# Key units of the first batch in earlier steps, and separate loads of up- and down-weights in a cross-attention and mixture-of-experts kernel

## What was changed

The six key units of batch 0 stand in the first three steps, two in each; the variance unit goes from step 6 to step 4, the multiplication of the first half of the keys of batch 0 from behind the steps into step 8, and the four early units of batch 1 stand in steps 5 to 8. Half of the context of batch 0 is issued from ScalarE's queue, behind the first of three parts of x. In the routed part up- and down-weights have semaphores of their own. Up-weights of groups 6 and 7 are issued when the up-products of groups 0 and 1 are done, and the down-weights behind them when the down-products are.

```diff
     WO_LOADS, X_LOADS = 12 * 16, 16
     X_PARTS = ((0, 7), (7, NT))
 
-    def load_y(self, sp, a, b):
-
-
-        for dq in range(4):
+    def load_y(self, sp, a, b, blocks=range(4)):
+
+
+        for dq in blocks:
             y, src = self.y[32 * dq:32 * dq + 32], a["ctx"][b, :, 32 * dq:32 * dq + 32]
             sp.dma_start(y[:, 0:KB_MAIN, :], src[0:32 * KB_MAIN].rearrange("(j k) d -> k j d", k=32)).then_inc(self.y_loaded, 16)
             sp.dma_start(y[0:MAIN - 32 * KB_MAIN, KB_MAIN, :], src[32 * KB_MAIN:MAIN]).then_inc(self.y_loaded, 16)
...
         D_RING, K_RING = WideRing(2), KeyRing(1)
         X_LOADS = ((0, 4), (4, 9), (9, NT))
         N_KEYS_LOADED, N_QUERIES_LOADED, N_VALUES_LOADED = 7, 4, 3
-        FIRST_KEYS = ((-3, 0, 0), (-3, 0, 1), (-3, 0, 2), (-3, 1, 0), (-2, 1, 1), (-2, 1, 2),
-                      (-2, 0, 0), (-2, 0, 1), (-2, 0, 2), (-2, 1, 0))
-        VAR_STEP = 6
+        FIRST_KEYS = (((-3, 0, 0), (-3, 0, 1)), ((-3, 0, 2), (-3, 1, 0)), ((-2, 1, 1), (-2, 1, 2)), (), (),
+                      ((-2, 0, 0),), ((-2, 0, 1),), ((-2, 0, 2),), ((-2, 1, 0),), ())
+        VAR_STEP, PRODUCT_STEP = 4, 8
         N_ZEROED, N_V_ZEROED = 5, 4
 
         def wait_unit(engine, unit, p):
...
                 sp.dma_start(qp.bk_cols[:, k, :], a[name][0, :].rearrange("(g p) -> p g", p=128),
                              allow_slow_non_contiguous=True).then_inc(keys_loaded, 16)
             sp.wait_ge(zeroed, 1)
-            sh.load_y(sp, a, 0)
+            sh.load_y(sp, a, 0, range(2))
             for k, name in enumerate(("Wk", "Wv")):
                 half(sh.wv[0], name, k, 1).then_inc(values_loaded, 16)
             sp.dma_start(sh.wv[1][:], a["Wkv_dca"][:, D:2 * D]).then_inc(values_loaded, 16)
...
                 pe.matmul(ps, qp.q_mat[:, md, :], qp.pairs[p], start=True, stop=True).then_inc(q_full, 1)
 
             def prepare(s):
-                b, g, c = FIRST_KEYS[s]
-                if s == VAR_STEP:
-                    unit_var(At(-2))
-                unit_k(At(b), g, c)
                 if qp.has(s):
                     pe.wait_ge(x_normed, s + 1)
                     turn_part("T", s, qp.pairs[s])
+                if s == VAR_STEP:
+                    unit_var(At(-2))
+                for b, g, c in FIRST_KEYS[s][0:1]:
+                    unit_k(At(b), g, c)
                 if qp.has(s - 3):
                     for md in range(2):
                         queries_part(s - 3, md)
                 if qp.has(s - 1):
                     project_part(s - 1)
+                for b, g, c in FIRST_KEYS[s][1:2]:
+                    unit_k(At(b), g, c)
                 if s == 1:
                     place_value_bias()
                 if qp.has(s - 2):
...
             x_rows = a["x"].rearrange("b s d -> (b s) d").rearrange("(n p) d -> p n d", p=128)
             for i, (n0, n1) in enumerate(X_LOADS):
                 act.dma_start(qp.x[:, n0:n1], x_rows[:, n0:n1]).then_inc(x_loaded[i], 16)
+                if i == 0:
+                    act.wait_ge(zeroed, 1)
+                    sh.load_y(act, a, 0, range(2, 4))
             act.dma_start(qp.wq, a["Wq"].rearrange("(c k) (h d) -> k c h d", k=128, d=HD)).then_inc(queries_loaded, 16)
             act.dma_start(qp.bq.rearrange("p h d -> p (h d)"), a["bq_rows"]).then_inc(queries_loaded, 16)
             act.dma_start(qp.ln_cols[:, 0:6], a["ln_cols"]).then_inc(queries_loaded, 16)
...
                 return qp.ps(wait_unit(act, unit, p)), q_free[qp.place(unit, p)[0]]
 
             def prepare(s):
-                b, g, c = FIRST_KEYS[s]
-                ev_k(At(b), g, c)
                 if qp.has(s):
                     ps, free = take_bank("T", s)
                     act.activation(qp.xnT[:, :, qp.tokens(s)], ps.rearrange("p (g t) -> p g t", g=G), ACT.Copy).then_inc(free, 1)
+                for b, g, c in FIRST_KEYS[s][0:1]:
+                    ev_k(At(b), g, c)
                 if qp.has(s - 3):
                     ps, free = take_bank("M1", s - 3)
                     act.activation(sh.qt[:, G:2 * G, qp.tokens(s - 3)], ps.rearrange("p (g t) -> p g t", g=G), ACT.Copy).then_inc(free, 1)
                 if qp.has(s - 1):
                     wait_taken(act, "P", s - 1)
                     act.activation(qp.squares[s - 1].rearrange("p (n d) -> p n d", n=2), qp.x[:, 2 * (s - 1):2 * s], ACT.Square).then_inc(q_squared, 1)
+                for b, g, c in FIRST_KEYS[s][1:2]:
+                    ev_k(At(b), g, c)
                 if s == VAR_STEP:
                     rstd_start(At(-2))
                 if qp.has(s - 2):
...
                     add_bias(1)
 
             def prepare(s):
-                b, g, c = FIRST_KEYS[s]
                 if s == VAR_STEP:
                     square_r0(At(0))
-                squares(At(b), g, c)
+                for b, g, c in FIRST_KEYS[s]:
+                    squares(At(b), g, c)
                 if qp.has(s - 1):
                     pool.wait_ge(q_rstd, s)
                     rows = slice(2 * (s - 1), 2 * s)
...
                     dve.tensor_copy(sh.qt[:, 0:G, qp.tokens(s - 3)], qp.ps(bank).rearrange("p (g t) -> p g t", g=G)).then_inc(q_free[bank], 1)
                 if s == VAR_STEP + 1:
                     newton_step(At(0))
+                if s == PRODUCT_STEP:
+                    normalise(At(0), 0)
                 if qp.has(s - 1):
                     bank = wait_unit(dve, "P", s - 1)
                     dve.tensor_tensor(qp.x[:, 2 * (s - 1):2 * s], qp.ps(bank).rearrange("p (n d) -> p n d", n=2),
...
                 norm_part(p)
             for s in range(qp.STEPS):
                 prepare(s)
-            normalise(At(0), 0)
             dve.wait_ge(q_full, len(qp.units))
             for t in v:
                 dve.memset(t[:, KT - 1], 0.0).then_inc(v_zeroed, 1)
...
         self.iota = env.iota
         self.w_up = [sb(f"w_up{i}", [128, 2, 4, 2 * F])[:] for i in range(W_BUFS)]
         self.w_down = [sb(f"w_down{i}", [FH, 2, 4, D]) for i in range(W_BUFS)]
-        self.loaded = loaded
-
-    def load(self, queue, a, q):
+        self.up_loaded, self.down_loaded = loaded
+
+    def load_up(self, queue, a, q):
         i, experts = q % len(self.w_up), slice(4 * q, 4 * q + 4)
         for c in range(2):
             for k, name in enumerate(("Wg", "Wu")):
                 queue.dma_start(self.w_up[i][:, c, :, k * F:(k + 1) * F],
-                                a[name][experts, c * 128:(c + 1) * 128, :].rearrange("e k f -> k e f")).then_inc(self.loaded[i], 16)
+                                a[name][experts, c * 128:(c + 1) * 128, :].rearrange("e k f -> k e f")).then_inc(self.up_loaded[i], 16)
+
+    def load_down(self, queue, a, q):
+        i, experts = q % len(self.w_up), slice(4 * q, 4 * q + 4)
+        for c in range(2):
             queue.dma_start(self.w_down[i][:, c],
-                            a["Wd"][experts, c * FH:(c + 1) * FH, :].rearrange("e f n -> f e n")).then_inc(self.loaded[i], 16)
+                            a["Wd"][experts, c * FH:(c + 1) * FH, :].rearrange("e f n -> f e n")).then_inc(self.down_loaded[i], 16)
 
 
 W_BUFS = 4
-LOADS = 6 * 16
+UP_LOADS, DOWN_LOADS = 4 * 16, 2 * 16
 
 
 def shared_expert(env, sh):
...
             ):
                 sp.dma_start(dst, src).then_inc(loaded, 16)
             for q in range(W_BUFS):
-                sh.load(sp, a, q)
+                sh.load_up(sp, a, q)
+                sh.load_down(sp, a, q)
 
         @block.gpsimd
         def _(pool):
...
         sh.w_up += [env.h.rearrange("p n d -> p (n d)")[:, 0:16 * F].rearrange("p (c e f) -> p c e f", c=2, e=4),
                     env.ctxT[:].rearrange("p g t -> p (g t)")[:, 0:16 * F].rearrange("p (c e f) -> p c e f", c=2, e=4)]
         sh.w_down += [sb(f"w_down{i}", [FH, 2, 4, D]) for i in (4, 5)]
-        sh.loaded += [sem("group_loaded4"), sem("group_loaded5")]
+        sh.up_loaded += [sem("up_loaded4"), sem("up_loaded5")]
+        sh.down_loaded += [sem("down_loaded4"), sem("down_loaded5")]
         gather = ctx.enter_context(nc.psum_tensor("gather", [128, 2, E * CAP], F32))
         up_ps_flat = ctx.enter_context(nc.psum_tensor("up_ps", [128, 512], F32))
         up_ps = [up_ps_flat[:], gather[:, 0, 0:512]]
...
         @block.sync
         def _(sp):
             sp.dma_start(own[:].rearrange("p q e -> p (q e)"), a["own"]).then_inc(loaded, 16)
-            sh.load(sp, a, 4)
+            sh.load_up(sp, a, 4)
+            sh.load_down(sp, a, 4)
+            for q in range(len(sh.w_up), QN):
+                sp.wait_ge(up_done, q - len(sh.w_up) + 1)
+                sh.load_up(sp, a, q)
             for q in range(len(sh.w_up), QN):
                 sp.wait_ge(down_done, q - len(sh.w_up) + 1)
-                sh.load(sp, a, q)
+                sh.load_down(sp, a, q)
             for n in range(NT):
                 sp.wait_ge(out_ready, n + 1)
                 sp.dma_start(x_out[:, n], x[:, n]).then_inc(stored, 16)
...
 
```

(8 more changed lines are left out.)

## The computation

```python
def _L0_xattn_ref(x, y, ...):                 # x: 32 x 56 x 256, y (context): 32 x 1500 x 128; 16 heads of 16
    y_dca, y_main = y[:, -16:, :], y[:, :-16, :]
    kv_dca = (y_dca @ Wkv_dca + bkv_dca).reshape(b, 16, 2, H, HD)
    k_dca, v_dca = _ln(kv_dca[:, :, 0], kn_dca_w, kn_dca_b), kv_dca[:, :, 1]
    q = _ln((x @ Wq + bq).reshape(b, s1, H, HD), qn_w, qn_b)
    kv = jnp.concatenate([y_main @ Wk + bk, y_main @ Wv + bv], axis=-1).reshape(b, s2, H, 2 * HD)
    k, v = _ln(kv[..., :HD], kn_w, kn_b), kv[..., HD:]
    ctx = _attn(q, k, v) + _attn(q, k_dca, v_dca)      # softmax(q k^T / 4) v, each by itself
    return ctx @ Wo + bo

def _L0_ffn_ref(x, ...):                       # 1792 tokens, 32 experts, top 4, at most 32 tokens an expert
    probs = softmax(x @ Wr); topw, topi = top_k(probs, 4); topw /= sum(topw)
    shared = silu(x @ Wsg) * (x @ Wsu) @ Wsd * sigmoid(x @ Wse)
    xe = (tokens gathered to their expert's 32 slots)
    g, u = silu(einsum('ech,ehf->ecf', xe, Wg)), einsum('ech,ehf->ecf', xe, Wu)      # f = 176
    ye = einsum('ecf,efh->ech', g * u, Wd)
    return shared + (ye scattered back to the tokens, by their weights)

x = x + _L0_xattn_ref(_layernorm(x), ctx_1024, ...)
x = x + _L0_ffn_ref(_layernorm(x), ...)
```

## The kernel as it stood

| what | value |
| --- | --- |
| median of 3 runs | 1426.29 us (1426.01 to 1434.4) |
| the profiled execution's own time | 1428.98 us |
| its span | 1427.2 us |
| TensorE busy | 1370.6 us (96%) |
| VectorE, ScalarE, GpSimd busy | 60%, 51%, 36% |
| mean granted TensorE clock | 0.969 |
| moved by DMA | 104.85 MB, mean 73 GB/s |

### Profiler output for the unedited kernel

How to read it: one execution, slowest core, us unless ns; L and a number is a source line. 1 busy time by engine, 2 the same in 40 slices (tenths; PEclk the granted TensorE clock), 3 DMA queues, 4 the chain that set the end, 5 groups by cost and what they waited for, 6 DMA issues and landing times. The chain is left out here.

```text
span 1427.2 us, 65277 instructions
## 1 busy us (share of the span) xinstructions
PE 1370.6 (96%) x29884; PEld 931.3 (65%) x29887; DVE 850.4 (60%) x1405; ACT 722.6 (51%) x1098; POOL 510.6 (36%) x674
## 2 busy tenths in 40 slices
PE   4899999999999999999999999999999898999979
PEld 2526667667676667666766676766776677456438
DVE  6556766766666666776666667666676404611531
ACT  2525666656665666666655666666665423210013
POOL 2334444444444444444444444444443222000000
PEclk9979999999999999999999999999999957999989
DMA  6133333333333333333333333333322109100441
GB/s 132 30 77 93 68 69 68 69 76 77 74 69 70 76 83 81 74 68 69 68 69 74 78 74 69 70 73 82 78 58 54 62 3 265 38 0 0 125 123 53
DMA packets 250385, 104.85 MB, mean 73 GB/s; under 512 B 210240, under 2 KB 241792, under 8 KB 250112
## 3 DMA queue, kind: packets, MB, share of 16 engines
q1 hardware_dynamic: 244730, 96.29, 29.7%
q10 hardware_dynamic: 5382, 4.40, 1.1%
HBM read 95.73 MB, written 4.91 MB: 71 GB/s over the span
## 5 line engine op out<-in xcount | busy, mean ns | idle before, releaser
L708 ACT ACTIVATE a_pt<-score 128x896 f32<-128x896 f32 x384 | 352.6, 918 | 257.8 <-PE score L485 132.9
L485 PE MATMUL score<-a_q_max,a_kT 32*128 32x112 f32 x6144 | 449.5, 285 | 1.5 <-ACT a_pt L708 0.8
L466 PE MATMUL wide<-a_kT,a_q_cur 32*112 32x512 f32 (+1 forms) x1536 | 419.9, 623 | 8.1 <-ACT a_pt L708 6.0
L912 DVE TENSOR_REDUCE a_m_part<-wide 112x2 f32<-112x1024 f32 x256 | 312.6, 1221 | 177.2 <-PE wide L466 172.9
L485 PEld LDWEIGHTS score<-a_q_max,a_kT 32*128 32x128 f32 x6144 | 380.5, 189 | 3.8 <-ACT a_pt L708 3.3
L787 POOL TENSOR_TENSOR a_sq<-kc 128x512 f32<-128x512 f32 x192 | 217.6, 1133 | 348.7 <-ACT kc L722 280.8
L540 PE MATMUL acc<-a_pt,a_v 128*32 128x56 f32 x12288 | 236.6, 218 | 2.0 <-issue 1.9
L466 PEld LDWEIGHTS wide<-a_kT,a_q_cur 32*112 32x112 f32 x1536 | 105.6, 170 | 181.5 <-issue 151.9
L914 DVE TENSOR_REDUCE a_m_part<-wide 112x2 f32<-112x920 f32 x128 | 142.7, 1114 | 124.6 <-PE wide L475 124.6
L540 PEld LDWEIGHTS acc<-a_pt,a_v 128*32 128x32 f32 x12288 | 178.1, 111 | 46.9 <-issue 4.8
L442 PE MATMUL key<-wv,a_yT 128*32 128x256 f32 x3008 | 202.6, 382 | 0.0
(11 more groups left out here) (240 smaller groups left out, 1591.4 us busy)
## 6 DMA issues: line engine op xcount, KB each, us to landing
a_r_wide<-a_r_rows SPq DMA_DIRECT2D x256, 175.8 KB
y<-in_ctx_dram SPq DMA_DIRECT2D x128, 184.0 KB
w_up<-in_Wg_dram SPq DMA_DIRECT2D x12, 352.0 KB
w_up<-in_Wu_dram SPq DMA_DIRECT2D x12, 352.0 KB
w_down<-in_Wd_dram SPq DMA_DIRECT2D x12, 352.0 KB
a_r_rows<-a_r SPq DMA_DIRECT2D x96, 23.2 KB, 1.7
y<-in_ctx_dram SPq DMA_DIRECT2D x128, 1.5 KB
y<-in_ctx_dram SPq DMA_DIRECT2D x128, 2.0 KB
```

The costliest lines, as they stand in the source:

```text
L466: m = pe.matmul(ps[0:PR, j % 2, 0:w], q_cur[n.par][r, g, :], kT[n.par][g][r, c * BANK:c * BANK + w], start=True, stop=True)
L485: m = pe.matmul(score[:, j % 2, k * PR:(k + 1) * PR], kT[it.par][g][r, t * 128:(t + 1) * 128], q_max[g][r, 0, :], start=True, stop=(t < KT ...
L708: act.activation(pt[e % 2][:].rearrange("p j k q -> p j (k q)"), score[:, :, 0:4 * PR], ACT.Exp).then_inc(probs_done, 1)
L912: ins = dve.tensor_reduce(m_part[g][0:PR, pairs, c], ps[0:PR], AX.X, ALU.max)
```

## Timing with the edit

New time over old: 0.9892, so faster.

The changed kernel takes 1410.98 us in the median of 4 executions (1405.31 to 1414.51), against 1428.12 us for the kernel before, measured again beside it: a ratio of 0.9892 with a 95% interval of 0.986 to 0.9923, which is 11 to 20 us. The profiled execution is the fastest of the four, 1405.31 us with a span of 1403.5 us; its mean granted TensorE clock is 0.987 (0.969 before), that of the other three 0.977 or 0.978.

The account below looks back on a forecast made before the run. It took TensorE to be held up in two places by waiting for a transfer, then working at half clock. Preparation 10 us plus routed experts 10 us made 20 us, giving 1407 us, range 1400 to 1416.

Parts of the forecast that it names:

- the sum: Whole kernel: 10 us from the preparation and 10 us from the routed experts, 20 us in all.
- The clock behind the hand-over: First scores, 76.22 to 93.73: clock of 0.50 no longer falls behind a gap of about 1 us, 7 us gained.
- the wait: Ahead of the first scores: the 2.08 us wait for the spread factors shrinks to about 1 us, 1 us gained.
- the step that failed: Preparation: three key units of about 1.06 us go from steps with TensorE full into early gaps, 2 us gained.
- the second queue: Start of the kernel: context and x share the same transfers, so nothing is taken for it.
- the forecast's 3 us: Up to the first scores: 1 us of wait and 2 us from three key units moved into early gaps.
- its main danger: Split load delays x and preparation some 6 us, clock still falls, down-weights still stop TensorE: about 1432 us; no separate chance.
- The routed experts: Groups 6 and 7: earlier up-weights, no wait for down-weights; 7 us idle time and about 3 us slow clock go, 10 us.
- The last weights: Routed experts: everything landed about 21.2 us after 1360.4, at 1381.6, when the last down-product wants its weights.

## Looking back

### Why the prediction was right in its result, and where its steps missed

Forecast were 1407 us in a range of 1400 to 1416 us; measured were 1410.98 us, 17.1 us below the kernel before by the medians where the sum said 20 us. By place, the traces give 6.8 us for the preparation and the hand-over behind it, where 10 us were forecast, and 10.9 us for the routed experts, where 10 us were forecast. Part of the nearness is thus luck, as the second miss makes up for some of the first.

**Main cause.** The kernel loses time twice where TensorE waits a few microseconds for a transfer and then works at half clock, and the change shortens the first wait and takes the second away. Ahead of the first scores (at the hand-over from the preparation to the main loop) the idle time goes from 2.08 us to 0.84 us, the granted clock behind it from 0.50 to 1.00, and the way from the first to the fifth score unit from 17.51 us to 9.49 us. In the routed experts the idle time of 7.07 us ahead of the last up-product goes, with the slow products behind it, and the way from the first slot comparison to the end of the last down-product falls from 61.85 us to 50.95 us. With only the preparation changed the kernel took 1421.9 us, a ratio of 0.9957 (0.9936 to 0.9978); with only the routed experts changed 1415.77 us, a ratio of 0.99 (0.9854 to 0.9945).

**The clock behind the hand-over: right, and tested.** The forecast gave 7 us to a clock that would no longer fall; the stretch gave 8.0 us against the kernel before, and 6.5 us against the kernel with only the routed experts changed, which has the old preparation. In all five traces with a gap of 0.84 us it took 9.49 us from the first to the fifth score unit; with a gap of 2.08 us it took 17.51 us, with 2.19 us 15.94 us. With the whole change in place and only a gap of 2.97 us put back, the clock fell to 0.50 again and the stretch took 15.94 us. What the change buys there is thus mostly the clock and not the wait, which the forecast put at 1 us and which came to 1.2 us (2.08 to 0.84 us). A gap of 2 us doesn't lower the clock everywhere: behind a wait of 1.94 to 2.17 us for the first slots, which all eight traces have, it fell for some 3.5 us in three of them and not in the other five. The Trainium skill, "TensorE: Matmul & The Clock Gate", Part 1, says that the chip sets this clock by how busy the engine has lately been, and lists two states, 1.2 and 2.4 GHz; by that rule, the trace agrees, as the clock reads 0.50 behind the gaps of 2.08 and 7.07 us, and 1.00 at the same places of the changed kernel.

**The preparation itself: the step that failed.** The forecast took 2 us for three key units moved from full steps into early gaps of TensorE. The traces show no such gain, and a loss in its place: the first scores start 1.2 us later (77.40 against 76.22 us) although the wait ahead of them is 1.2 us shorter, so the preparation ahead of that wait got 2.4 us longer. The gaps that it counted on lie in the first three steps, but the moved units stand ahead of the projections there: three key units instead of two ahead of the first projection, and five instead of three ahead of the second. The kernel before:

```profile
26.26 1.89 PE L589 MATMUL wide<-a_pt,qt 128*128 128x256 f32 x8
...
30.33 1.89 PE L589 MATMUL score<-a_pt,qt 128*128 128x256 f32 x8
```

The changed kernel:

```profile
28.98 2.67 PE L589 MATMUL wide<-a_pt,qt 128*128 128x256 f32 x8
...
35.05 1.99 PE L589 MATMUL score<-a_pt,qt 128*128 128x256 f32 x8
```

The first projection starts 2.7 us later than before and the second 4.7 us later. From there to the first scores the changed kernel is 3.5 us faster (42.35 us against 45.89 us), of which 1.2 us are the shorter wait. The projections head the chain of norms that sets the pace of a step, and work in front of them costs although the engine has idle time in that step. That is read from the traces; the places of the units weren't tried apart. The nearest run has the whole change with the context on one queue as before: there it takes 6.7 us from the first key unit to the first projection, against 5.1 us in the kernel before, so the second queue isn't all of it. The size of the loss isn't settled: in the five traces with the new preparation and no gap put back the first scores start at 75.4 to 79.0 us, in the two with the old one at 76.2 and 77.6 us. None comes to the 73.2 or 74.6 us that the forecast's 3 us would have made of these two.

The forecast also took nothing for the second queue, and named as its main danger that the split load holds up x by some 6 us. In that run the variance of x was ready 4.5 us earlier (12.59 against 17.10 us), yet the first key unit only 0.6 us, as the turn of the context came hardly sooner, and the first projection 1.4 us, in one trace. So the danger was real in its first link and small in its cost.

The multiplication of the keys inside step 8 takes 1.17 and 2.00 us on VectorE while GpSimd works, against 0.69 and 1.16 us behind the steps. The Trainium skill, "GPSIMD Engine Reference", Specifications, says that GpSimd's interfaces to the on-chip memory are shared with VectorE, with contention when VectorE's instruction has two inputs in that memory; the trace agrees, with those durations. It isn't seen to delay the first scores: from the last turn to the last norm product it is 1.6 us in both traces (72.99 to 74.61, and 70.57 to 72.19 us).

**The routed experts: right in mechanism, 0.9 us small.** Forecast were 7 us of idle time and 3 us of slow clock, 10 us; measured 10.9 us, of which 7.5 us are idle time (8.1 us before and 0.6 us after, from the first down-product on) and 3.4 us slow products. Two things inside were off. The last weights were to land just as the last down-product wants them, 21.2 us after the first issue; in fact the transfers, issued from 1348.10 us, are over before 1368 us, and that product waits only 0.60 us, for VectorE. And there were 0.52 us of idle time at group 6 as well, which went too. Tried apart in one trace each, the earlier and reordered issue without the separate waits left a stretch of 54.5 us and a wait of 1.95 us, now at group 6; the separate waits and the new order with issues as late as before left 55.4 us and 4.0 us of waits.

**Why the spans of the two traces differ by 23.7 us and the medians by 17.1 us.** The changed kernel's trace is that of its fastest execution. 5.6 us of the difference lie between the fifth score unit and the first slot comparison, in code that the change leaves alone. In the two traces with the old preparation that stretch is 1236.96 and 1235.84 us; in six with the new one it goes from 1231.41 to 1240.65 us, 1236.3 us in the mean. So it shows no gain. What varies is how long the clock stays at half near the end of attention: the last attention batch starts to run slowly near 1138 us in the kernel before and not until 1150 us in the changed one; in the trace with the longest such stretch, 1240.65 us, near 1133 us. Why it sets in earlier or later wasn't tried. The other two differences, 6.8 and 10.9 us, make 17.7 us, close to the 17.1 us of the medians.

### What to carry to other kernels

Price a wait of TensorE by what its clock does behind it: look in the trace at the durations of the same instruction before and after the gap, and count the whole slow stretch (here 8 us behind a gap of 2 us), then take away what the engine waits for or shorten the wait. Where a buffer's parts are freed and needed at different times, give each part its own release, its own place in the queue and its own wait; here the early issue or the separate wait alone, with the new order, left 1.95 and 4.0 us of gaps. Idle time in a step isn't free room when the new work stands ahead of the instruction that starts the step's chain.

### What the runs showed of the hardware that I had not expected

The same transfers run at different rates by what they carry. In the changed kernel the up-weights come first and the down-weights last:

```profile
1350.00:1354.00 4.00, 4.00 (x62) 1.88 (x53) 1.75 (x5) 1.02 (x3) 0.00 (x0) 1.00 1.09 350
1354.00:1358.00 4.00, 4.00 (x53) 1.89 (x53) 2.64 (x8) 1.08 (x3) 0.00 (x0) 1.00 1.09 317
1358.00:1362.00 4.00, 4.00 (x59) 1.90 (x52) 1.89 (x6) 1.02 (x3) 0.00 (x0) 1.00 0.79 192
1362.00:1366.00 4.00, 4.00 (x52) 1.93 (x53) 2.63 (x7) 1.08 (x3) 0.00 (x0) 1.00 0.76 176
```

The last column goes from 350 GB/s to 176 GB/s, and the share of the DMA engines from 1.09 to 0.76; mixed, as in the kernel before, they ran at 219 to 276 GB/s between 1368 and 1380 us. The down-weights fill 88 partitions, the up-weights 128; whether that is the reason wasn't tried.

At the start of the kernel durations double although the granted clock reads 1.00. In the changed kernel a key unit takes 1.93 us at 24.30 us, and 1.07 and 1.06 us from 31.58 us on:

```profile
24.30 1.93 PE L429 MATMUL key<-a_yT,wk 128*32 128x512 f32 x8 [0.81 <-ACT kc L729]
...
31.58 1.07 PE L429 MATMUL key<-a_yT,wk 128*32 128x512 f32 x8
...
34.05 1.06 PE L429 MATMUL key<-a_yT,wk 128*32 128x512 f32 x8
```

The slow stretch around the first of these reads a clock of 1.00 (the number before the last two):

```profile
22.00:26.00 4.00, 3.19 (x16) 0.20 (x8) 3.97 (x13) 0.69 (x1) 1.17 (x1) 1.00 0.69 108
```

The first projection, which takes 1.89 us in the kernel before, where it comes at 26.26 us, takes 2.67 us here at 28.98 us. By the durations the fast stretch begins later in the changed kernel, which is a part of what its preparation lost; the clock column doesn't show it, so at the start the durations are the better witness.

A gap of about 2 us doesn't always lower the clock. Behind the same wait for the first slots, the products ran at 0.38 us throughout in five traces and at 0.63 us for some 3.5 us in three. Inside the preparation, too, both outcomes stand: behind 1.81 us of idle time a key unit took 1.06 us in the kernel before, and behind 2.34 us at the same place 1.92 us with only the routed experts changed. So a gap is to be priced by what followed it in several traces and not in one.
